# Zero products on TensorE between the stages of an eight-stage transformer kernel

### What does this kernel compute?

```python
x = x + L0_xattn(layernorm(x), ctx); x = x + L0_ffn(layernorm(x))   # a0; m0: 64 experts, top 8
x = x + L1_xattn(layernorm(x), ctx); x = x + L1_ffn(layernorm(x))   # a1; two local layers
x = x + L2_xattn(layernorm(x), ctx); x = x + L2_ffn(layernorm(x))   # a2; m2: 8 experts, top 2, capacity
x = x + L3_xattn(layernorm(x), ctx); x = x + L3_ffn(layernorm(x))   # a3; m3: 8 experts, top 2
```

### Which lines change?

A zero tile `k.filler` of 128x128 in bf16 is set once at the beginning. A new function `fill(k, bank, n)` issues n products of it, 128x512 each, into a PSUM bank that holds nothing live at that point; it signals no one. It is called at 27 places in the code: ahead of waits in the first and last steps of the attentions, at the beginning of blocks, and behind PE's last product of blocks. At four places a wait is set ahead of it, for the bank. In m3's experts PE's order and the place of SyncE's loads change as well.

```diff
+def fill(k, bank, n):
+
+    for _ in range(n):
+        k.nc.tensor.matmul(bank[:, 0:4 * P], k.filler[:, :], k.filler[:, :].unsqueeze(1).broadcast_to([P, 4, P]), start=True, stop=True)
...
@@ fourth_attention
                 ahead.load_tile(sp, 0)
-                ahead.load_owned_w1(sp, 1)
-                for t in range(1, EARLY):
-                    ahead.load_tile(sp, t)
...
                 def return_x(t):
+                    if t == T - 1:
+                        pe.wait_ge(exped, NG * T)
+                        fill(k, score_ps[0], 4)
...
                 def count(t):
+                    if t == T - 1:
+                        fill(k, score_ps[0], 8)
...
-                every_step(T, (0, turn), (3, turn_p), (3, mix), (4, return_x), (1, lambda t: score(t, 0)), (1, lambda t: score(t, 1)),
+                fill(k, out_ps, 15)
+                def fill_first(t):
+                    if t == 0:
+                        fill(k, out_ps, 4)
+                every_step(T, (0, turn), (0, fill_first), (3, turn_p), (3, mix), (4, return_x), (1, lambda t: score(t, 0)), (1, lambda t: score(t, 1)),
...
                 nc.tensor.matmul(pos_ps, k.ones[:, :], sofar[T % 3][:, :], start=True, stop=True, skip_group_check=True).then_inc(totalled, 1)
+                fill(k, turned_ps, 22)
@@ low_rank_attention
                 def turn_p(t):
+                    if t == 0:
+                        fill(k, pt_ps[2], 7)
...
                 def shared_down(c):
+                    if c == T // 4 - 1:
+                        fill(k, score_ps[0], 8)
                     pe.wait_ge(hidden, c + 1)
...
                     if c + 2 < T // 4:
                         shared_gate_up(c + 2)
+                fill(k, score_ps[0], 5)
@@ head_attention
                 pe.wait_ge(h.loaded, 64)
+                fill(k, out_ps, 2)
...
+                def fill_first(t):
+                    if t < 2:
+                        fill(k, out_ps, 2)
+                def fill_turn(t):
+                    if t == T - 1:
+                        pe.wait_ge(lowered, NB * T)
+                        fill(k, score_ps[0], 4)
+                def fill_last(t):
+                    if t >= T - 3:
+                        fill(k, out_ps, 4)
-                every_step(T, (0, turn), (2, lambda t: turn_p(t, 0)), (3, turn_o), (2, lambda t: turn_p(t, 1)), (4, return_x),
-                           (2, lambda t: value(t, 0)), (3, project), (0, query), (2, lambda t: turn_p(t, 2)), (2, lambda t: value(t, 1)),
-                           (5, count), (4, route_x), (0, score), (2, lambda t: value(t, 2)))
+                every_step(T, (0, turn), (0, fill_first), (2, lambda t: turn_p(t, 0)), (3, fill_turn), (3, turn_o), (2, lambda t: turn_p(t, 1)), (4, return_x),
+                           (2, lambda t: value(t, 0)), (3, project), (0, query), (0, fill_first), (2, lambda t: turn_p(t, 2)), (2, lambda t: value(t, 1)),
+                           (5, fill_last), (5, count), (4, route_x), (0, score), (2, lambda t: value(t, 2)))
+                fill(k, out_ps, 26)
@@ second_attention
                 pe.wait_ge(warm, 1)
+                fill(k, fa_ps[1], 36)
...
+                    if step == 1:
+                        fill(k, fa_ps[1], 4)
                     if step < T:
                         turn(step)
...
                 pe.wait_ge(vw3_copied, A3_PAIRS)
+                fill(k, fa_ps[1], 12)
@@ narrow_experts
                 project_heads()
+                pe.wait_ge(y_copied, npair)
+                fill(k, y_ps[0], 5)
@@ wide_experts
-                ahead.load_owned_w1(sp, EARLY - 1)
+                ahead.load_tile(sp, 1)
+                ahead.load_owned_w1(sp, 1)
+                ahead.load_tile(sp, 2)
+                ahead.load_owned_w1(sp, 2)
...
             def _(pe):
+                fill(k, y_ps[0], 6)
                 pe.wait_ge(ahead.weights_in, 16 * ahead.weights_n)
...
-                every_step(N, (0, turn), (1, up), (2, down))
+                every_step(N, (1, up), (0, turn), (2, down))
@@ halved_experts
             def _(pe):
+                fill(k, turned_ps[0], 16)
...
+                fill(k, turned_ps[0], 26)
@@ local_attention
                 pe.wait_ge(ready, 2)
+                fill(k, score_ps[0], 2)
...
                 def project_q(t):
                     if t == 0:
+                        fill(k, score_ps[0], 2)
...
                 turn_inv(LAST - 2)
+                pe.wait_ge(o_copied.sem, o_copied.at(LAST - 2, "ocopied"))
+                fill(k, c_ps, 7)
                 score(LAST)
...
                 turn_inv(LAST)
+                fill(k, score_ps[0], 5)
                 output(LAST)
+                fill(k, c_ps, 16)
@@ local_feed_forward
+                fill(k, t_ps[0], 9)
                 for t in range(T - 4, T, 2):
                     down(t)
+                fill(k, t_ps[0], 3 if l == 0 else 7)
```

More of the change, by code:

```diff
@@ L3875, in program @@
         k.minus_half = s.sb("minushalf", [P, 16])
+        k.filler = s.sb("filler", [P, P], BF16)
         k.zeros = s.sb("zeros", [P, 4 * PAYLOAD])
@@ L3901, in _ @@
                 nc.vector.memset(k.minus_half[:, :], -0.5)
+                nc.vector.memset(k.filler[:, :], 0.0)
         k.heads = Heads(k, d["a2"])
```

### What does the profiler show before the change?

How to read it: one execution, slowest core, us unless ns; L and a number is a source line. 1 busy time by engine, 2 the same in 40 slices (tenths; PEclk the granted TensorE clock), 3 DMA queues, 4 the chain that set the end, 5 groups by cost and what they waited for, 6 DMA issues and landing times. The chain is left out here.

```text
span 2191.4 us, 39364 instructions
## 1 busy us (share of the span) xinstructions
PE 2038.0 (93%) x12891; PEld 1524.9 (70%) x12891; DVE 1101.9 (50%) x4160; ACT 936.8 (43%) x2965; POOL 613.9 (28%) x554
## 2 busy tenths in 40 slices
PE   7999999778999898899989899699997999699999
PEld 4676688555666555566645588588885677599998
DVE  5786344577777532777744368612222566312121
ACT  4564233255777421677742155222221666233332
POOL 0677466422222100222210012312222122222222
PEclk9999899799999999999999899799998999799999
DMA  7802699776700101000010171111222711466662
GB/s 284 303 20 65 222 337 337 213 253 238 278 11 11 68 1 40 6 10 10 11 35 1 60 266 42 52 31 28 35 55 73 230 35 40 181 176 185 181 179 55
DMA packets 153294, 255.35 MB, mean 117 GB/s; under 512 B 27756, under 2 KB 116495, under 8 KB 151798
## 3 DMA queue, kind: packets, MB, share of 16 engines
q1 hardware_dynamic: 123670, 224.62, 29.2%
q0 software_dynamic: 29424, 28.21, 7.3%
HBM read 165.95 MB, written 101.04 MB: 122 GB/s over the span
## 5 line engine op out<-in xcount | busy, mean ns | idle before, releaser
L2850 ACT ACTIVATE m3e_ht<-m3e_h_bank,m3w_b 128x128 f32<-128x128 f32 x312 | 89.2, 368 | 191.4 <-PE m3e_h_bank L2822 191.4
L3468 ACT ACTIVATE la_probs<-la_probs,la_nb,la_invnorm 128x256 f32<-128x256 f32 x256 | 150.2, 594 | 0.0
L2833 PE MATMUL m3e_y_bank<-m3w_w,m3e_ht 128*128 x624 | 141.0, 379 | 0.0
L3011 ACT ACTIVATE m2e_ht<-m2e_h_bank,m2w_b 128x270 f32<-128x270 f32 x128 | 62.3, 487 | 179.7 <-PE m2e_h_bank L2973 179.7
L987 POOL DMA_INDIRECT m_xbuf<-m0w_rows,m0w_slots x128 | 125.6, 981 | 39.7 <-issue 36.9
L2797 POOL DMA_INDIRECT out<-m3e_y,m3e_dest x39 | 60.4, 1548 | 237.5 <-DVE m3e_y L2885 211.2
L2948 POOL DMA_INDIRECT m_sum<-m2e_y,m2e_dest x48 | 70.2, 1462 | 197.9 <-DVE m2e_y L3059 192.2
L2833 PEld LDWEIGHTS m3e_y_bank<-m3w_w,m3e_ht 128*128 128x128 f32 x624 | 115.7, 190 | 14.1
L2862 DVE COPY m3e_xt<-m3e_turned_bank 128x256 f32<-128x256 f32 x39 | 16.6, 425 | 214.7 <-PE m3e_turned_bank L2810 214.7
L2973 PE MATMUL m2e_h_bank<-m2e_xt,m2w_w 128*128 128x270 f32 x512 | 122.3, 397 | 0.0
L2985 PE MATMUL m2e_y_bank<-m2e_ht,m2w_w 128*128 128x270 f32 x512 | 119.4, 391 | 0.0
(11 more groups left out here) (523 smaller groups left out, 4845.8 us busy)
## 6 DMA issues: line engine op xcount, KB each, us to landing
m3w_w<-in_m_w SPq DMA_DIRECT2D x32, 1024.0 KB, 6.3
m_xbuf<-all_zeros SPq DMA_DIRECT2D x38, 528.0 KB, 6.0
m2w_w<-in_m_w SPq DMA_DIRECT2D x16, 1024.0 KB, 11.9
m3e_w<-in_m_w SPq DMA_DIRECT2D x15, 1024.0 KB, 6.6
m0w_wgu<-in_m_gu SPq DMA_DIRECT2D x16, 768.0 KB, 14.0
m_xbuf<-all_zeros SPq DMA_DIRECT2D x16, 576.0 KB, 14.0
m0w_down<-in_m_down SPq DMA_DIRECT2D x23, 384.0 KB, 15.0
m_sums<-all_zeros SPq DMA_DIRECT2D x16, 512.0 KB
```

What stands on the lines that cost most here:

```text
L2833: last = nc.tensor.matmul(y_ps[t % 2][0:R, 0:D], h_t[t % 2][:, c, :], ahead.w2[:, bass.ts(e, 1), c, :].rearrange("p o f -> p (o f)"), star ...
L2850: last = nc.scalar.activation(h_t[t % 2][:, 4 * half + i, :], h_ps[t % 2][half][:, i * R:(i + 1) * R], m.act, bias=ahead.b1[:, bass.ds(e * ...
L3468: last = nc.scalar.activation(probs[u][:, hh, :], probs[u][:, hh, :], ACT.Exp, bias=nb[u][:, hh:hh + 1], scale=inv_norm[u][:, hh:hh + 1], ...
```

### What were the times without the change?

| | us |
|---|---|
| median of 3 runs | 2195.2 (2193.4 to 2196.1) |
| profiled execution | 2193.2 |
| its span, first to last instruction | 2191.4 |
| PE busy | 2038.0 (93%) |
| VectorE (DVE) busy | 1101.9 (50%) |
| ScalarE (ACT) busy | 936.8 (43%) |
| GpSimd (POOL) busy | 613.9 (28%) |
| mean granted PE clock | 0.961 |

### Did it help?

New time over old: 0.9894, so faster.

The changed kernel takes 2170.2 us (median of 4 runs, 2168.1 to 2173.5) against 2194.3 of the kernel before; the ratio is 0.9894, 95% interval 0.9880 to 0.9908. That is 24.1 us less (23.3 by the ratio), where 28.2 was forecast. The profiled execution has a span of 2166.2 us in 2168.1, 25.2 less than the profile before, and a mean granted clock of 0.990 (before: 0.961).

What follows compares the result with a forecast made beforehand. PE bounds the kernel nearly everywhere, running at half clock around changes of stage. Clock terms of 27.6 us plus 2.6 for m3 less 2.0 for overruns give 28.2 us, so 2167 us; range 2155 to 2182.

Steps and rivals of the forecast that it cites:

- rival 3: Whole kernel: the clock doesn't count zero products as work, slow stretches stay, m3's 0.9 us remain; 2195 us, chance 0.05.
- Rival 1: Attention and m3 starts are relays where PE idles and the clock falls again; gain stays small, 2180 us, chance 0.22.
- Rival 2: Zero products run at the low clock, so groups of 36, 42 and 41 overrun their waits; 2210 us, chance 0.04.
- First attention's drain and m0's start: End of the first attention and beginning of m0's experts: full clock gives 4.1 us, from 2.3 to 5.9.
- Local attentions' and feed-forwards' starts: First products of these four stages at full clock: 2.2 us per local attention, 1.7 us per feed-forward.
- Second attention's start: Beginning of the second attention, VectorE busy and DMA engines full: 1.5 us gained, from 0 to 7.
- Third attention's start: First tiles, a relay of PE, ScalarE and VectorE: 3.0 us gained, from 1.9, at most 8.1.
- Last scores of the local attention: Last scores of the first local attention, 3.30 us of PE: 1.2 us gained, from 0.6 to 1.6.
- The drains of the third and fourth attentions: Last steps of both: 0.8 us (0 to 2.6) in the third, 1.0 us (0 to 1.3) in the fourth.
- Overruns: Zero products holding up block ends or next first products at about 20 places: 2 us lost, from nothing to 4.
- m2's start: Beginning of m2's experts, 7.00 us of PE ahead of a full stage: 3.5 us gained, from 3.0.
- m3: Start of m3's experts: new order 1.6 us less 0.7 for a copy wait, clock 1.7; 2.6 us, 0.9 to 4.6.

Runs made afterwards that it cites:

- the runs with none and with short ones: The changed kernel with every zero product left out, ratio to before 0.9997; the changed kernel with its 322 zero products 16 columns wide instead of 512, ratio 0.9988.
- both executions: The changed kernel's first profiled execution, and a second one with nothing changed; measured 2170.2 us (ratio 0.9894) and 2170.5 us (ratio 0.9901).
- without the eight inner products: The changed kernel without the eight single zero products inside the third attention's first two steps, the nine around its beginning kept; ratio to before 0.9916.
- m3's loads alone: The changed kernel with its loads moved, but m3's products behind the next tile's transposes again; 2166.8 us, ratio to the kernel before 0.9886.

### Why the prediction came out as it did

- **What bounds the kernel, and the price of a zero product**: right. The long stages are unchanged, and 0.22 and 0.42 us are what the products cost.
- **Where the clock falls**: the prediction had it fall only where PE's own digit falls. That was misread: in the first row PE is busy for 7.27 of 7.30 us at 0.50, and the slice in which it lies, 219 to 274 us, has PE at 9 and the clock at 8.
- **The forecast's mechanism** against rival 3: shown, by the runs with none and with short ones. Rivals 1 and 2 gave 2180 and 2210; neither came, but a part of each is in the table. Rival 2's place was the wrong one: not the 36, 42 or 41 ahead of a stage, but the eight of the fourth attention's drain and the 22 behind it ran at low clock, in some executions, for 1.0 us.
- **First attention's drain and m0's start**: 4.1 forecast, 3.65 in both executions. **Local attentions' and feed-forwards' starts**: 2.2, 2.2 and 3.4, measured 2.0 to 2.3, 0.6 to 2.0, and 2.9. Half of PE's low-clock time is the right price where products follow one another.
- **Second attention's start**: 1.5 forecast, 0.5 to 0.7, within its bounds, but the kernel without zero products gained 1.9 there, so it isn't shown that even these come from them; a slow stretch of 6.9 us remains there, with the DMA engines full (1.06) and VectorE busy for 6.61 of it.
- **Third attention's start**: the step that was most off, 3.0 for 6.2. The prediction held that at double speed PE's share would be low again and that the clock would fall back. PE's share did fall: without the eight inner products it is busy for 9.93 of 14.00 us, against 16.23 of 18.7 before. But the clock did not fall back with it, save for one stretch of 3.4 us, and 5.2 us of gain stayed. PE had been the slow member of the relay, not the waiting one; the row at 0.50 said so already (16.23 us against 8.67 for VectorE), and the upper bound of 8.1 was the nearer end. Rival 1's relay argument fails here for the same reason. PE's share of the stretch alone would not have told it: at the second attention's start it was as high (13.99 of 16.4 us), but VectorE's was too (14.23).
- **Last scores of the local attention**: 1.2 forecast, -0.2. PE came 1.6 us ahead there (at 722.3 us of before), kept 0.3 of it by 725.7, since it waits for other engines in between (0.84 us for VectorE's `la_ot` in one place), and lost 0.46 at the stage's end to its own products.
- **The drains of the third and fourth attentions**: 1.8 forecast, -2.1 in the first execution, 1.6 in the second. The mechanism was right and the size depends on where the clock fell in the steps ahead.
- **Overruns**: 2.0 forecast. Shown are 0.46 us behind each local attention and, in some executions, the 1.0 us of the count. The prediction took a margin from the idle time ahead of the next block's first product. That was the wrong place to read it, since the time from a block's end to the first product is there however late PE comes.
- **m2's start**: 3.5 forecast, 2.6 and 0.2. With the same 16 products PE was idle just ahead of the first transposes for 0.70 and for 1.89 us, and in the second execution a slow stretch of 6.8 us followed. m3's loads alone had 1.70 us there and gained 2.7, so what decides is open.
- **m3**: 2.6 forecast, 2.0 and 1.9. The products did start 1.85 us sooner behind the first transposes, for the 1.6 given, and the copy wait of 0.7 came, as two of 1.1 in all. But 0.9 was booked to the new order, and with the moved loads the order brings none: both tiles land together. What is left falls to the moved loads and the clock, and the runs don't part them: this part gains 1.7 without zero products, 1.7 with m3's edits undone, and 2.0 and 1.9 with both.

The sum of 28.2 was 3.0 and 5.5 us too high against the two profiles, 4 to 5 against the runs of the first series and 6.5 against those of the second (ratio 0.9901). The errors of the attention starts and of the drains have opposite signs, so by luck it is closer than its terms. The upper ends of the terms add up to 48 us, not to the 45 that the prediction names beside its rivals.

### What carries over to other kernels?

Where the granted clock falls at changes of stage, long products of nothing in the idle time can buy back part of what it costs, here 23 to 25 of at most 53 us (half of PE's time at low clock). First see whether PE is the only busy engine in that stretch: the third attention's start, with PE busy for 16.23 us and VectorE for 8.67, gave 6.2 of 8.1 us, also in a relay; the second's, with both busy for 14, gave 0.7 at most. Where something critical waits right behind a group, make it so short that it fits into its wait at the low clock too, and don't put so many behind a block's last product that PE ends the block: an overrun of 2.15 us cost 2.15. Leaving a gap open isn't safe either: one of 2.14 us cost nothing at one feed-forward, one of 2.27 us cost the whole 1.7 us at the other. Judge such a change place by place, over two executions, since slow stretches in the middle of stages wander and each is worth 1.5 to 3 us.

### What did the runs show that was not expected?

- PE idle for 2.14 us after eight products left the clock at 1.00 at the first feed-forward; idle for 2.27 us after eight products at the second it fell to 0.50, as it did after 3.48, 3.57 and 6.26 us. At m2's start it stayed after 0.70 and 1.70 us and fell, in the second execution, after 1.89. The length of the last gap alone doesn't tell which.
- Two executions of the same kernel, within 0.3 us of each other in their terms from the first attention's drain to the first local attention, differ by 2.0 to 2.4 us at the third attention's drain and at m2's start, with the slow stretches at 1371 and 1388 us in one and at 1405 us in the other.
- The clock can fall where PE is nearly busy: in the row at 1371.30 PE has 6.80 of 6.80 us of work at 0.50, and its longest idle time in the 7 us before was 0.63.
